# Feed-forward groups in the last attention chunks, weights rounded one job ahead, first tile and W_q loaded in f32

## The edit

- The 30 slots after the last projection group hold the first 30 of the 32 W_fc groups of the first 512-token tile (`pe_h` with a bank of the ring pR, `act_gelu` behind it). The second pass begins with the two that are left, and `pe_y_first` then takes the four W_proj pieces one after another, each for all four 128-token groups.
- W_fc and W_proj become four buffers each, laid out in SBUF so that each one replaces tiles of the first pass that are free by then. W_fc quarters are loaded 12 and 6 slots before, and (two) at the end of the projections; W_proj quarters at the end of the projections, after the last attention output, and at the end of the first pass.
- The maximum jobs run in slots 24 to 167 (16 to 130 before) and the rounding in slots 174 to 369 (137 to 381 before). GpSimd scales a block one job ahead, and VectorE adds a half one slot after TensorE's product.
- SyncE issues the transposed loads and the x loads at other places of the six slots; GpSimd normalizes a chunk at slot 5 and not 3.
- The bf16 copy of the first pass's result (x1b) is no longer stored chunk by chunk from SBUF, but tile by tile from HBM to HBM.
- The first input tile and W_q come by SyncE's queue in f32 and are cast by VectorE (x, second half of W_q) and ScalarE (first half); the other weights are issued by GpSimd after them.

```diff
     NSLOT = NT1 * NG
-    W0 = 16
-    WS = W0 + (NSLOT - W0) * 5 // 16
+    W0 = 24
+    WS = W0 + (NSLOT - W0) * 2 // 5
     SC_A, SC_B, SC_C, QS0 = WS, WS + 2, WS + 4, WS + 6
     slot_wmax = [W0 + j * (WS - W0) // NJ for j in range(NJ)]
-    slot_half = [QS0 + i * (NSLOT - 2 - QS0) // (2 * NJ) for i in range(2 * NJ)]
+    slot_half = [QS0 + i * (NSLOT - 14 - QS0) // (2 * NJ) for i in range(2 * NJ)]
         return [i for i in range(2 * NJ) if slot_half[i] == n]
+    def rounded_at(n):
+        first = [0] if n == QS0 else []
+        return first + [i // 2 + 1 for i in half_at(n) if i % 2 == 0 and i // 2 + 1 < NJ]
             ring_uses.append(("q", n))
+        else:
+            ring_uses.append(("f", n - NSLOT))
         if n >= NG + NS and n % NS >= 4:
...
             for s in range(NS):
-                if s == 0:
-                    if c + 1 < NCH:
-                        sp_kT(e, c + 1)
-                    if c > 0:
-                        sp_oT(e, c - 1)
-                if s == 1:
+                n = NG + NS * c + s
+                if s == 1 and c + 1 < NCH:
+                    sp_kT(e, c + 1)
+                if s == 2:
                     sp_x(e, c)
-                sp_jobs(e, NG + NS * c + s)
-        e.wait_ge(p_o, NCH)
-        sp_x1T(e, 0)
-        sp_oT(e, NCH - 1)
+                if s == 5:
+                    sp_oT(e, c)
+                if n == NSLOT - 6:
+                    e.wait_ge(v_ring, 2 * NJ + NB)
+                    for i in range(2):
+                        e.wait_ge(d_qs[i], 8 * NJ)
+                    sp_x1T(e, 0)
+                if n == NSLOT:
+                    load_wpj(e, 0)
+                if c == NCH - 1 and s == 4:
+                    e.wait_ge(p_o, NCH)
+                    load_wpj(e, 1)
+                sp_jobs(e, n)
+        load_wpj(e, 2)
+        e.wait_ge(p_wo, 2 * NCH)
+        load_wpj(e, 3)
         pass1_done(e)
         e.dma_start(out=bpb[:], in_=bproj_d.broadcast_to([128, D])).then_inc(d_bp, 16)
-        for gr in range(2):
-            sp_xr(e, gr)
-        for b in range(4):
-            e.dma_start(
-                out=WpjT[:].rearrange("p (c f) -> p c f", f=D)[:, b * 8:b * 8 + 8, :],
-                in_=wpq_d[b * 1024:b * 1024 + 1024, :]
-                .rearrange("(c p) f -> c p f", p=128).transpose([1, 0, 2])).then_inc(d_wp[b], 16)
-        for gr in range(2, NCH):
+        for gr in range(NCH):
             sp_xr(e, gr)
+    def sp_wq(e, hf, i):
+        e.dma_start(out=wq_f32[hf][:, i * 1024:i * 1024 + 1024].rearrange("p (c d) -> p c d", d=512),
+                    in_=wqT_d[i * 256:i * 256 + 256, hf * 512:hf * 512 + 512]
+                    .rearrange("(c p) d -> c p d", p=128).transpose([1, 0, 2])
+                    ).then_inc(d_wq[4 * hf + i], 16)
+    def wq_half(hf, i):
+        return WqT[:].rearrange("p (c d) -> p c d", d=D)[:, 2 * i:2 * i + 2, hf * 512:hf * 512 + 512]
+    def load_wpj(e, b):
+        e.dma_start(
+            out=WpjT[b][:].rearrange("p (c f) -> p c f", f=D),
+            in_=wpq_d[b * 1024:b * 1024 + 1024, :]
+            .rearrange("(c p) f -> c p f", p=128).transpose([1, 0, 2])).then_inc(d_wp[b], 16)
     def sp_jobs(e, n):
-        if n >= NSLOT:
-            return
         for j in wmax_at(n):
                 sp_ring(e, NJ + i + NRING)
-        for i in half_at(n):
+        for i in half_at(n - 1):
             if i % 2 == 1:
...
                     pool_xf(e, c // CPT + 2)
-                if s == 0 and c == NCH - CPT:
-                    load_wfc(e)
+                if n == NSLOT - 12:
+                    e.wait_ge(p_qkv, NSLOT - 16)
+                    for i in range(4):
+                        e.wait_ge(d_x1[i], 16)
+                    pool_xb(e, 0)
+                    load_wfc(e, 0)
+                if n == NSLOT - 6:
+                    e.wait_ge(p_qkv, NSLOT - 8)
+                    load_wfc(e, 1)
+                if n == NSLOT:
+                    e.wait_ge(p_qkv, NSLOT)
+                    load_wfc(e, 2)
+                    load_wfc(e, 3)
                 pool_jobs(e, n)
                     pool_state(e, c)
-                if s == 3 and c >= 2:
+                if s == 5 and c >= 2:
                     pool_x1(e, c - 2)
                 e.wait_ge(d_bp, 16)
+            if gr % CPT == 0 and gr // CPT + 1 < NT1:
+                pool_xb(e, gr // CPT + 1)
             e.wait_ge(d_yr[gr % 4], 16 * (gr // 4 + 1))
...
-    def load_wfc(e):
-        e.wait_ge(p_qkv, NSLOT)
-        for i in range(2):
-            e.wait_ge(d_qs[i], 8 * NJ)
-        for qq in range(4):
-            e.dma_start(
-                out=WfcT[:].rearrange("p (c f) -> p c f", f=FF)[:, :, qq * 1024:qq * 1024 + 1024],
-                in_=wfq_d[:, qq * 1024:qq * 1024 + 1024]
-                .rearrange("(c p) f -> c p f", p=128).transpose([1, 0, 2])).then_inc(d_wf[qq], 16)
+    def load_wfc(e, qq):
+        if qq == 0:
+            for i in range(2):
+                e.wait_ge(d_qs[i], 4 * NJ)
+        e.dma_start(
+            out=WfcT[qq][:].rearrange("p (c f) -> p c f", f=1024),
+            in_=wfq_d[:, qq * 1024:qq * 1024 + 1024]
+            .rearrange("(c p) f -> c p f", p=128).transpose([1, 0, 2])).then_inc(d_wf[qq], 16)
+    def pool_xb(e, t):
+        e.dma_start(out=x1b_d[t * T1:(t + 1) * T1, :], in_=x1s_d[t * T1:(t + 1) * T1, :]
+                    ).then_inc(d_xb[t % 2], 16)
-        for i in half_at(n):
-            if i % 2 == 0:
-                j = i // 2
-                r = NJ + NB + j
-                m = weight_rows(j)[2]
-                if j == 0:
-                    e.wait_ge(v_gm, 4)
-                e.wait_ge(d_ring[r % NRING], 16 * (r // NRING + 1))
-                w = wst[r % NRING]
-                e.tensor_scalar(w[:], w[:], sim[:, m:m + 1], MAGIC, OP.mult, OP.add
-                                ).then_inc(g_t1, 1)
+        for j in rounded_at(n):
+            r = NJ + NB + j
+            m = weight_rows(j)[2]
+            if j == 0:
+                e.wait_ge(v_gm, 4)
+            e.wait_ge(d_ring[r % NRING], 16 * (r // NRING + 1))
+            w = wst[r % NRING]
+            e.tensor_scalar(w[:], w[:], sim[:, m:m + 1], MAGIC, OP.mult, OP.add
+                            ).then_inc(g_t1, 1)
...
                     ).then_inc(d_x1[c % 4], 16)
-        e.dma_start(out=x1b_d[c * 128:(c + 1) * 128, :], in_=xr1[c % 4][:]
-                    ).then_inc(d_x1[c % 4], 16)
...
         t, g = n // NG, n % NG
-        if g == 0:
-            e.wait_ge(d_xf[t % 2], 16 * (t // 2 + 1))
-        if t == 0 and g % 4 == 0 and g < 16:
+        if n == 0:
+            e.wait_ge(v_x0, 4)
+            e.wait_ge(a_wq, 4)
+        if n == 4:
+            e.wait_ge(v_wq, 4)
+        if g == 0 and t > 0:
+            e.wait_ge(d_xf[t % 2], 16 * ((t + 1) // 2))
+        if t == 0 and g in (8, 12):
             e.wait_ge(d_w[g // 4], 16)
...
                     pe_qkv(e, n)
+                else:
+                    pe_h(e, n - NSLOT, wait_bank(e, ("f", n - NSLOT))[:])
                 if s == 0 and c < NCH:
...
         for t in range(NT1):
-            e.wait_ge(d_x1T, 16 * (t + 1))
-            for fc in range(NFC):
+            for fc in range(NFILL if t == 0 else 0, NFC):
                 n = NFC * t + fc
-                if t == 0 and fc % 8 == 0:
-                    e.wait_ge(d_wf[fc // 8], 16)
+                if t == 1 and fc < 4:
+                    e.wait_ge(v_r2, fc // 2 + 1)
                 if n >= 4:
                     e.wait_ge(a_g, n - 3)
-                for dc in range(8):
-                    mm = e.matmul(pF[n % 4][:],
-                                  WfcT[:, dc * FF + fc * 128:dc * FF + fc * 128 + 128],
-                                  x1_fm[:, dc * T1:(dc + 1) * T1],
-                                  start=(dc == 0), stop=(dc == 7))
-                mm.then_inc(p_h1, 1)
+                pe_h(e, n, pF(n))
             if t == 0:
-                pass1_done(e)
-                e.wait_ge(v_r1, 2 * NCH)
+                pe_y_first(e)
+                continue
             for ic in range(CPT):
                 gr = CPT * t + ic
-                if gr >= 2:
-                    e.wait_ge(v_r2, gr - 1)
+                e.wait_ge(v_r2, gr - 1)
                 for hf in range(2):
                     for fc in range(NFC):
-                        if gr == 0 and hf == 0 and fc % 8 == 0:
-                            e.wait_ge(d_wp[fc // 8], 16)
                         if ic == 0 and hf == 0:
                                       h_sb[:, fc * T1 + ic * 128:fc * T1 + ic * 128 + 128],
-                                      WpjT[:, fc * D + hf * 512:fc * D + hf * 512 + 512],
+                                      WpjT[fc // 8][:, fc % 8 * D + hf * 512:fc % 8 * D + hf * 512 + 512],
                                       start=(fc == 0), stop=(fc == NFC - 1))
                     mm.then_inc(p_h2, 1)
+    def pe_h(e, n, ph):
+        t, fc = n // NFC, n % NFC
+        if fc == 0:
```

(131 more changed lines are left out.)

8 lines of the change are left out of this document (1 added, 7 removed).

## The computation

```python
x = _layernorm(x + attn(x)); x = _layernorm(x + ffn(x))          # no affine part

# attn: 8 heads of 128, causal linear attention without softmax
q, k, v = x @ Wq.T, x @ Wk.T, x @ Wv.T                            # per head
o = causal sum of (q . k) v                                       # running state k v
denom = maximum(abs(sum(q * cumsum(k))), 1.0)
o = rmsnorm(o / denom, norm_w);  return o @ Wo.T

# ffn: 1024 -> 4096 -> 1024
def fake_quant_weight(w):
    scale = jnp.max(jnp.abs(w)) / 127.0                           # one scale per matrix
    return jnp.clip(jnp.round(w / scale), -128, 127) * scale
h = gelu(x @ fq(W_fc).T + b_fc + 2 * (x @ A_fc.T) @ B_fc.T)
y = h @ fq(W_proj).T + b_proj + 2 * (h @ A_proj.T) @ B_proj.T
```

## Where the time went without the edit

| | before |
|---|---|
| time, median of 3 (lowest to highest) | 3114.92 us (3105.65 to 3126.05) |
| profiled execution | 3108.49 us |
| its span, slowest core (core 7) | 3107.0 us |
| spans of the cores | 3086.7 to 3107.0 us |
| mean granted TensorE clock | 0.971 to 0.977 |
| TensorE busy | 2894.8 us, 93% |
| VectorE, ScalarE, GpSimd busy | 905.1, 916.9, 504.8 us |
| chain that ended last | PE 83%, DMA 7%, DVE 3%, issue 3%, SPq 2% |

### One profiled run, no edit

One profiled execution on the slowest core, in us unless ns is written; L12 is line 12 of the kernel. 1 busy time (PEld: TensorE's weight loads), 2 busy tenths in 40 slices (PEclk: granted clock), 3 DMA queues, 4 the chain that ended last, 5 costly groups with the idle time before them and its releaser, 6 DMA issues.

```text
span 3107.0 us, 40994 instructions; the slowest of 8 cores (3086.7 to 3107.0 us)
## 1 busy us (share of the span) xinstructions
PE 2894.8 (93%) x14470; PEld 1339.5 (43%) x14470; DVE 905.1 (29%) x1872; ACT 916.9 (30%) x1569; POOL 504.8 (16%) x482
## 2 busy tenths in 40 slices
PE   5789999988989898399999999999999999999998
PEld 2344444443444344244444444444444444444443
DVE  1567765555555465401100100110010010011001
ACT  1233333332333233133233223223323322322331
POOL 1112222222222222201100110110110011011001
PEclk9899999999999999799999999999999999999999
DMA  9998997976877775951210210121121021012101
GB/s 149 172 206 221 221 188 174 184 153 156 171 177 167 162 181 140 227 173 41 68 41 28 68 55 21 61 68 28 41 68 41 28 68 55 29 53 68 35 34 41
DMA packets 307318, 331.06 MB, mean 107 GB/s; under 512 B 210368, under 2 KB 235200, under 8 KB 307104
## 3 DMA queue, kind: packets, MB, share of 16 engines
q1 hardware_dynamic: 252336, 210.82, 28.1%
q0 software_dynamic: 54784, 117.62, 16.5%
HBM read 202.72 MB, written 100.66 MB: 98 GB/s over the span
## 4 chain that ended last, share of the span: by engine, by line
PE 83%; DMA 7%; DVE 3%; issue 3%; SPq 2%; POOL 1%; DVEq 0%; ACT 0%; POOLq 0%; ACTq 0%
PE pP L586 28%; PE pF L568 28%; PE pR L453 10%; PE pR L509 6%; PE pR L458 5%; DMA o2f<-ap 5%; SPq L310 1%; PE pR L536 1%; DMA wst<-wfcT 1%; DMA WqT<-wqT 1%; PE pA L494 1%; PE pA L497 1%; PE pS L485 1%; DVE xr L672 1%; DVE qo L741 1%
## 5 line engine op out<-in xcount | busy, mean ns | idle before, releaser
L586 PE MATMUL pP<-WpjT,h_sb 128*128 128x512 bf16 x4096 | 886.7, 379 | 0.0
L568 PE MATMUL pF<-x_fm,WfcT 128*128 128x512 bf16 x4096 | 886.7, 379 | 0.0
L586 PEld LDWEIGHTS pP<-WpjT,h_sb 128*128 128x128 bf16 x4096 | 400.8, 98 | 483.3
L568 PEld LDWEIGHTS pF<-x_fm,WfcT 128*128 128x128 bf16 x4096 | 400.8, 98 | 483.3
L915 ACT ACTIVATE h_sb<-pF,bfc_sb,svm 128x512 bf16<-128x512 f32 x512 | 395.9, 777 | 436.8 <-PE pF L568 436.6
L509 PE MATMUL pR<-WoT,o2f 128*128 128x512 bf16 x1024 | 273.1, 416 | 132.1 <-DMA o2f<-ap 76.8
L436 POOL DMA_DIRECT2D y<-xr x64 | 36.6, 572 | 1568.8 <-DVE xr L765 1556.8
L453 PE MATMUL pR<-x_fm,WqT 128*128 128x512 bf16 x1024 | 252.1, 396 | 42.2 <-DMA WqT<-wqT 34.0
L752 DVE SCALAR_TENSOR_TENSOR xr<-pP,svm,xr 128x1024 f32<-128x1024 f32 x64 | 82.2, 1284 | 666.1 <-PE pP L586 666.1
L458 PE MATMUL pR<-WvT,x_fm 128*128 128x512 bf16 x1024 | 242.9, 385 | 3.2 <-DMA WvT<-wvT 2.1
L880 ACT ACTIVATE junk<-xr 128x1024 bf16<-128x1024 f32 x64 | 67.6, 1056 | 601.6 <-DVE xr L752 601.6
(11 more groups left out here) (82 smaller groups left out, 1755.4 us busy)
## 6 DMA issues: line engine op xcount, KB each, us to landing
wst<-wfcT SPq DMA_DIRECT2D x64, 512.0 KB, 6.7
xr<-x SPq DMA_DIRECT2D x64, 512.0 KB, 5.5
x1s<-xr POOLq DMA_DIRECT2D x64, 512.0 KB, 3.7
wst<-wprojT SPq DMA_DIRECT2D x64, 512.0 KB, 5.0
xr<-x1s SPq DMA_DIRECT2D x64, 512.0 KB, 3.8
y<-xr POOLq DMA_DIRECT2D x64, 512.0 KB, 3.0
x_fm<-xT POOLq DMA_DIRECT2D x16, 1024.0 KB, 17.1
x1b<-xr POOLq DMA_DIRECT2D x64, 256.0 KB, 5.3
```

The lines of the kernel that those rows point to most:

```text
L568: mm = e.matmul(pF[n % 4][:], WfcT[:, dc * FF + fc * 128:dc * FF + fc * 128 + 128], x1_fm[:, dc * T1:(dc + 1) * T1], start=(dc == 0), stop ...
L586: mm = e.matmul(pP[gr % 2][:, hf * 512:hf * 512 + 512], h_sb[:, fc * T1 + ic * 128:fc * T1 + ic * 128 + 128], WpjT[:, fc * D + hf * 512:fc ...
```

## Timing with the edit

The edit saved 5.5% of the run time.

The changed kernel takes 2946.84 us (median of four executions, three of them from 2937.64 to 2947.06 us) against 3120.49 us for the kernel before beside it (median of four, three of them from 3105.65 to 3126.05 us). The ratio is 0.9449, with an interval from 0.9392 to 0.9505: 5.5% faster. In some executions one die shows a lower granted clock and the time is far higher, so all ratios, and the times given for the experiments, leave those executions out.

The account below looks back on a forecast made before the run. TensorE was taken to set the time nearly everywhere, busy 93% of the span, so only its waits could pay: 3115 - 10 (start) - 27 (last chunks) - 8 (middle) = 3070 us; predicted 3068 us, from 3038 to 3096.

Parts of the forecast that it names:

- the term for the middle of the first pass: Middle of the first pass: 53.7 us of WoT matmuls waiting for VectorE's xr should shrink; 8 us gained.
- The denser rounding: First pass: rounding at 1.53 slots per half for 1.91 adds load; in the slower case it adds waits of VectorE.
- The last chunks: End of first pass: 30 feed-forward groups, 52 us of matmuls, moved into TensorE's pauses; pass ends 25 us later, net gain 27 us.
- a hold-up of 15 us: Last chunks: WfcT 2 and 3 and the first WpjT, 6 MB starting together, delay transposes by perhaps 15 us.
- The start: Before the first projection: plain f32 loads of x and W_q bring the first matmul to 18 to 24 us; 10 us gained.
- The prediction's way to a slower kernel: Interleaved groups wait for late weights and transposes, WpjT loads unhidden, rounding adds waits: 60 us, ending at 3130 us; slower 0.04.

## Afterwards

### Why the prediction was wrong

The prediction gave 3068 us, 3038 to 3096; the kernel took 2946.84 us. (Its terms of 10, 27 and 8 us add up to 3070 us; the other 2 us have no term.) The direction was right, the size was not: 47 us forecast, about 172 measured.

**The step that failed is the term for the middle of the first pass.** The prediction took 8 us off for it, out of 53.7 us in which matmuls with W_o waited for VectorE's sum xr. On the slowest core the stretch from the first matmul to the last projection gained 156 us of the span's 162, and 148 us by the medians of the eight cores. The main cause is that VectorE now adds a rounded half one slot after TensorE's LoRA product, and no longer in the same slot. With that (and SyncE's store with it) put back, the kernel took 3017.81 us, 72 us more, with an uncertainty of some 25 us; 57 us of it are in the rounding stretch, by the medians of the cores (690.3 and 747.4 us). With GpSimd's scaling put back as well the kernel took 3023 to 3031 us, 82 us more. Three things were missed in pricing the term:

- VectorE's own idle time was not looked at. It stood 147.7 us before TensorE's LoRA product between 120 and 1000 us, and it ran what came behind in the order of its program, so what the attention chunk and the matmul banks needed queued up behind an operation that nobody was in a hurry for. With the addition back in its slot it stood 124.0 us for that product between 550 and 1000 us, for 33.9 us in the changed kernel. TensorE's row for xr showed only one of the results.
- The clock was not priced. TensorE idled 78.5 us of the rounding stretch before and 5.7 us after, and the granted clock rose from 0.96 to 1.00 of full speed, 2.4 GHz; the same matmuls took 711.5 us and then 685.3 us. In the stretch of the maximum jobs it rose from 0.92 to 0.99, and they took 381.0 and then 356.5 us. Some 50 us of the gain are thus matmuls that run faster, in the same stretches in which the engine pauses less. The page Trainium Architecture — The Big Picture of the Trainium skill (note to its table of engines) gives 1.2 GHz for a cold and 2.4 GHz for a warm TensorE; the rows here agree in direction.
- The order of SyncE's transfers was read as of no weight. With the transposes of k and of the attention result (o2f) back at the start of a chunk, alone, the kernel took 34 us more, with 29.1 us of waits for o2f between 120 and 1080 us. Up to the last projection it lost 57 us on its slowest core; some of that came back in the last chunks. The 37.5 us of such waits before stand in the same view as the 53.7 us, and were left out of the sum. With this order and the rounding order both put back the kernel took 107 us more.

The denser rounding (1.53 slots a half for 1.91), counted as a load, cost nothing that can be seen: TensorE was busy 685.3 of 691.0 us. With the bf16 copy stored chunk by chunk again the kernel took some 22 us more, and with the old spacing of the maximum jobs some 15 us more; the measurement can't tell either from nothing. These and the 107 us make 144 of 172 us.

**The last chunks** were to give 27 us net. By the medians of the cores, the last projection to the first W_proj matmul gained 30 us (136.3 and 106.7 us), close to the term. But that is the middle of two cases, and not what the prediction described. On four cores TensorE stood 34.0 to 40.1 us at the first of the moved groups, for the transposed x1, where the prediction had a hold-up of 15 us; they gained 8 to 16 us. On the other four that wait did not occur, and they gained 44 to 50 us. The time is that of the slowest core, which had the wait of 40.1 us and gained 8.7 us. The sizing of the work moved was right (30 groups of 8 matmuls of 0.216 us). The moved groups were never taken out alone, so what they are worth in the changed kernel stays open.

**The start** was to give 10 us and gave none: 34.0 us before, 34.6 after. The loads were nearly as fast as thought (227 GB/s over the first 34.6 us, for 106 over the first 30 us before), and the last cast of W_q's first half began at 22.84 us. But TensorE's program begins with a wait for four small constants, and the change had put them behind 6 MB of x and W_q in SyncE's queue. The timeline of the kernel after:

```profile
8.49 5.25 SPq L324 DMA_DIRECT2D wq_hi<-wqT  x4
...
19.20 0.80 SPq L280 DMA_DIRECT2D bfc_sb<-bfc  x1
...
22.84 1.04 ACT L1015 CAST WqT<-wq_lo 128x1024 bf16<-128x1024 f32 x1 [6.54 <-DMA wq_lo<-wqT]
...
34.62 1.87 PE L533 MATMUL pR<-x_fm,WqT 128*128 128x512 bf16 x4 [34.62 <-DMA bfc_sb<-bfc]
```

The cast was done at 23.9 us, within the forecast 18 to 24; the bias bfc_sb, which no projection needs, landed 15.1 us after its issue, and only then did TensorE begin. The step that failed here is that the first matmul waits for its operands: it waits for the slowest of all that its program names. No run put the constants first, so the 10.7 us between are an estimate of what that would give. The casts on ScalarE and VectorE are what lets SyncE's queue carry these loads: the page DMA: Bandwidth & Descriptors of the Trainium skill (SWDGE vs HWDGE vs iDMA) assigns plain and transposing transfers to SyncE or ScalarE and casting ones to GpSimd; the rows agree, with WkT still cast on GpSimd's queue.

The prediction's way to a slower kernel, late weights and denser rounding, did not come: the first W_proj groups waited only 3.8 us, for ScalarE's last Gelu. Late transposes, which it also named, did come, on four of the eight cores.

### What to carry to other kernels

When an engine that is only a third busy still works in order for everyone, look at what it waits for itself, and put a slot between a helper's product and its use: here that was worth 57 us in the stretch concerned, and 52 us of matmuls moved into the last chunks gained 8 to 50 us, by core. Waits of TensorE spread over a stretch can cost more than their length. In the rounding stretch before, 79 us of idle time came with 26 us of slower matmuls. The single wait of 40.1 us did not: behind it TensorE was busy 82.1 us at a granted clock of 0.98. That it is the spreading that makes the difference was not tested. When loads are reordered, go through every wait that the first instruction has, small constants too. And look at every core: where a stall falls on some cores only, the metric takes the slowest.

### What the hardware showed that was not expected

A transposing transfer from HBM can hold SyncE's queue for tens of microseconds while bulk loads run. The queue of SyncE in the kernel after, at the 40.1 us wait:

```profile
1073.01 1.41 SPq L375 DMA_TRANSPOSE o2f<-ap  x1
1074.67 35.77 SPq L393 DMA_TRANSPOSE x_fm<-x1b  x1
1110.58 10.35 SPq L367 DMA_TRANSPOSE ktm<-k_sb  x1
1121.03 3.18 SPq L383 DMA_DIRECT2D xr<-x  x1
1124.36 4.29 SPq L375 DMA_TRANSPOSE o2f<-ap  x1
1128.70 6.51 SPq L333 DMA_DIRECT2D WpjT<-wpq  x1
```

The issue of the 512 x 1024 transpose alone takes 35.77 us beside the W_fc quarters, which land 18 to 45 us after their issue here, and everything behind it in the queue is late too. It is not the wait for its source: the copy x1b had landed at 1071.98 us. On the eight cores of this one kernel the same issue takes 14.9 to 38.3 us, 29.1 us and more on the four that then wait for x1 and 18.4 us and less on the others; what sets the two cases apart is open. Before, issued after the W_fc loads had ended, it took 4.4 to 5.5 us; with the old order of the transposes 10.8 to 19.7 us, and with the copy stored by chunks 4.4 to 11.8 us. In those two kernels TensorE's longest waits for o2f near there are 11.8 and 10.6 us on the slowest core, so the pause was shorter and not only elsewhere. That the loads are the reason was seen side by side, and not tested by taking them away.
